# B and C rows through DRAM transfers, a reordered prelude and loop head, and the next pair's first LayerNorm, q, k and v in the preceding slot

**Profile.** How to read it: one execution, slowest core, us unless ns; L and a number is a source line. 1 busy time by engine, 2 the same in 40 slices (tenths; PEclk the granted TensorE clock), 3 DMA queues, 4 the chain that set the end, 5 groups by cost and what they waited for, 6 DMA issues and landing times.

```text
span 4978.4 us, 63142 instructions
## 1 busy us (share of the span) xinstructions
PE 3769.8 (76%) x20736; PEld 2368.9 (48%) x20736; DVE 3438.5 (69%) x5985; ACT 2091.2 (42%) x3715; POOL 600.2 (12%) x452
## 2 busy tenths in 40 slices
PE   3587778777787777778777787877878877787766
PEld 1354536454363554535445363544635545364533
DVE  3267686776867767586676867768586676867767
ACT  0243444433445343353533445343453533445343
POOL 0000202011020100202011020110202011020101
PEclk7688888887888888888888888878888888888878
DMA  4121220112111021220212111121220212201100
GB/s 90 29 32 30 31 32 11 25 30 34 29 31 25 9 34 30 32 32 4 32 30 32 32 25 24 17 34 30 32 32 4 32 30 32 32 17 20 27 3 3
DMA packets 82064, 135.62 MB, mean 27 GB/s; under 512 B 14202, under 2 KB 75794, under 8 KB 76946
## 3 DMA queue, kind: packets, MB, share of 16 engines
q1 hardware_dynamic: 81684, 130.87, 16.5%
HBM read 87.83 MB, written 42.99 MB: 26 GB/s over the span
## 4 chain that ended last, share of the span: by engine, by line
PE 50%; DVE 21%; issue 19%; ACT 7%; POOL 2%; DMA 1%; SPq 1%; DVEq 0%; POOLq 0%; ACTq 0%
PE ps_bc L709 6%; DVE sb_hst L1145 6%; PE ps_bb L755 5%; PE ps_am L574 5%; PE ps_sc L523 3%; PE ps_bc L731 2%; DVE sb_mx L977 2%; PE ps_sc L521 2%; PE ps_bc L733 2%; PE ps_bc L732 2%; DVE sb_dbu L1171 2%; PE ps_sc L550 2%; PE ps_am L576 2%; PE ps_bb L685 2%; ACT sb_tmp L1414 2%
## 5 line engine op out<-in xcount | busy, mean ns | idle before, releaser
L709 PE MATMUL ps_bc<-sb_hst,sb_ident 128*128 128x512 f32 x1024 | 573.8, 689 | 254.2 <-DVE sb_hst L1154 254.2
L1145 DVE TENSOR_TENSOR_SCAN sb_hst<-sb_da,sb_dbu 128x1024 f32<-128x1024 f32 x256 | 599.1, 2340 | 3.5 <-ACT sb_da L1512 0.2
L977 DVE TENSOR_REDUCE sb_mx<-ps_sc 128x4 f32<-128x1024 f32 (+1 forms) x384 | 459.4, 1219 | 176.2 <-PE ps_sc L523 173.7
L1414 ACT ACTIVATE sb_tmp<-ps_sc 128x768 f32<-128x768 f32 x512 | 411.6, 811 | 302.4 <-PE ps_sc L554 299.1
L1661 POOL TENSOR_TENSOR sb_nb_acc<-sb_nb_acc,sb_brow 128x512 f32<-128x512 f32 x256 | 335.6, 1311 | 1236.8 <-ACT sb_brow L1546 1236.8
L521 PE MATMUL ps_sc<-sb_mask_qk,sb_identb 128*128 128x256 bf16 (+1 forms) x768 | 298.9, 389 | 199.4 <-DVE sb_mx L977 112.4
L709 PEld LDWEIGHTS ps_bc<-sb_hst,sb_ident 128*128 128x128 f32 x1024 | 201.4, 212 | 474.3 <-DVE sb_hst L1154 325.7
L755 PE MATMUL ps_bb<-sb_down,sb_hst 128*128 128x128 f32 x2048 | 306.0, 295 | 119.0 <-DVE sb_hst L1237 106.3
L1512 ACT ACTIVATE sb_da<-sb_dt,sb_decay 128x510 f32<-128x510 f32 x512 | 338.8, 712 | 113.3 <-DVE sb_hst L1145 113.1
L523 PE MATMUL ps_sc<-sb_ks,sb_qs 72*128 72x256 bf16 (+1 forms) x2048 | 364.4, 297 | 0.0
L574 PE MATMUL ps_am<-sb_tmp,sb_vaug 128*32 128x256 f32 x2048 | 339.9, 408 | 24.8 <-ACT sb_tmp L1414 13.4
(11 more groups left out here) (220 smaller groups left out, 7245.9 us busy)
## 6 DMA issues: line engine op xcount, KB each, us to landing
part_scratch<-sb_parts SPq DMA_DIRECT2D x288, 128.0 KB, 2.4
sb_qs<-part_scratch SPq DMA_DIRECT2D x128, 256.0 KB
sb_ks<-part_scratch SPq DMA_DIRECT2D x128, 256.0 KB
sb_xin<-in_x SPq DMA_DIRECT2D x16, 256.0 KB, 2.8
sb_qs<-part_scratch SPq DMA_DIRECT2D x32, 128.0 KB
sb_ks<-part_scratch SPq DMA_DIRECT2D x32, 128.0 KB
out_y<-sb_nb_acc SPq DMA_DIRECT2D x16, 256.0 KB, 2.3
sb_da<-in_w SPq DMA_DIRECT2D x1, 1024.0 KB
```

Of the source, the lines that this page charges most:

```text
L709: last = mm(bc.buf("y")[:, d * T:(d + 1) * T], ident[:, :], hsr.buf(use)[:, j * T:(j + 1) * T], start=False, stop=(g == NCH - 1 and j == 1))
L977: V.tensor_reduce(mx[:, 2 * s + qt, h0:h0 + 2 * T // n], sc.buf(use).rearrange("p (h k) -> p h k", k=n), AX.X, ALU.max, negate=True).then_ ...
L1145: V.tensor_tensor_scan(hsr.buf(use), dar.buf(use), dbr.buf(use), 0.0, ALU.mult, ALU.add)\
L1414: A(pr.buf(use), sc.buf(use)[:, 0:768], ACT.Exp, scale=SCALE).then_inc(sc.sem_free(use), 1)
```

**Timings so far.**

| | us |
|---|---|
| median of 3 runs | 4982.6 |
| lowest and highest | 4978.48, 4984.44 |
| the profiled execution's own time | 4980.98 |
| span of the profile | 4978.4 |
| TensorE busy | 3769.8 (76%) |
| VectorE busy | 3438.5 (69%) |
| ScalarE busy | 2091.2 (42%) |
| spreading matmuls, L685, x512 | 208.8, 408 ns each |
| mean granted TensorE clock | 0.841 of full speed |

**Computes.**

```python
x = x + attn0(layernorm(x))          # 16 heads of 8, causal, rope on q and k
x = x + ffn0(layernorm(x))           # attention + top-2 of 8 experts
x = x + mamba(layernorm(x))
x = x + ffn1(layernorm(x))           # top-4 of 16 experts

# mamba, cut: 256 inner channels, 16 states
u = silu(conv(u) + conv_b)
dbc = einsum('bld,rd->blr', u, W_x)
dt_in = dbc[..., :DTR]
Bm = dbc[..., DTR:DTR + DSTATE]
Cm = dbc[..., DTR + DSTATE:]
dt = softplus(einsum('blr,dr->bld', dt_in, W_dt) + dt_bias)
dA = exp(dt[..., None] * A)
dBu = dt[..., None] * Bm[:, :, None, :] * u[..., None]
h = dA * h + dBu                     # scan over time
y = einsum('bdn,bn->bd', h, C)
```

**Patch.** Two parts. First, B and C: ScalarE copies the whole dbc product to SBUF once, one transfer writes its 32 rows to DRAM, and sixteen transfers (one each for B and C of each group, 4 KB read 128 times, 512 KB written) put them on all partitions. The spreading matmuls, the ScalarE row copies and the split into three bf16 parts are gone. The order of the prelude and of the loop's head is new: four maxima passes of the second sequence move from the prelude behind the first six score groups into chunks 0 and 1, later scores come one chunk later (none at chunk 1), and the transposes of the first attention's outputs go to the PSUM bank that held the rows. SyncE's single list of transfers is now merged from both halves. Second, the next front pair's statistics, LayerNorm, transpose, q, k and v move from the slot's head to the end of the slot before it, around the last two experts.

```diff
...
-SCORES_AT = [[6, 7], [8, 9], [10, 11], [12, 13], [14, 15]] + [[]] * (2 * NCH - 5)
-OUT_AT, NEXT_AT = 5, 8
...
+SCORES_AT = [[6, 7], [], [8, 9], [10, 11], [12, 13], [14, 15]] + [[]] * (2 * NCH - 6)
+OUT_AT, NEXT_AT = 6, 9
...
-ROWS_FIRST = [(0, k) for k in range(4)] + [(1, 0), (1, 1)]
-ROWS_AT = [[(g + 1 + d, k) for k in ((0, 1) if d else (2, 3)) if g + 1 + d < NCH] for g in range(NCH) for d in range(ND)]
...
-    return (up + smax[0] + smax[1][:2] + [("mT", a, 0)] + smax[1][2:] + [("mT", a, 1)]
-            + probs[0][:6] + [vt[0][0]] + probs[0][6:] + probs[1][:2] + [vt[0][1]] + probs[1][2:6]
-            + [vt[1][0]] + probs[1][6:] + [vt[1][1]])
+    mt = [("mT", a, s) for s in range(NSEQ)]
+    if a == 0:
+        return (up + smax[0] + mt[:1] + smax[1][:2] + probs[0][:6] + smax[1][2:4] + probs[0][6:] + smax[1][4:] + mt[1:]
+                + probs[1])
+    return (up + smax[0] + smax[1][:2] + mt[:1] + smax[1][2:] + mt[1:] + probs[0][:6] + [vt[0][0]] + probs[0][6:]
+            + probs[1][:2] + [vt[0][1]] + probs[1][2:6] + [vt[1][0]] + probs[1][6:] + [vt[1][1]])
...
+            def next_x(it):
+                for mark in counted(norm_x.at(it, 1), xbias_ready.at(it, 1)):
+                    sp.wait_ge(*mark)
+                sp.dma_start(xin[:, :, :], x_dram[it + 1]).then_inc(x_loaded.sem, 16)
+            def dbc_rows(it):
+                made, copied = counted(bb.released(it, "dbc"), dbc_out.at(it, 16))
+                sp.wait_ge(*made)
+                sp.dma_start(bc_dram[:, :], dtin[0:2 * NS, :]).then_inc(dbc_out.sem, 16)
+                sp.wait_ge(*copied)
+            def b_rows(it, g):
+                if g >= 2:
+                    read, = counted(dbr.filled(it, (g - 2, ND - 1)))
+                    sp.wait_ge(*read)
+                sp.dma_start(brow[:, g % 2, :, :],
+                             bc_dram[2 * g:2 * g + 2, :].unsqueeze(0).to_broadcast([P, 2, T]))\
+                  .then_inc(b_in[g % 2].sem, 16)
+            def c_rows(it, g):
+                read, = counted((base_ready.at(it, 1), out_stored.at(it, 0))[g] if g < 2
+                                else hsr.filled(it, (g - 2, ND - 1)))
+                sp.wait_ge(*read)
+                sp.dma_start(crow[g % 2], bc_dram[NS + 2 * g:NS + 2 * g + 2, :].unsqueeze(0).to_broadcast([P, 2, T]))\
+                  .then_inc(c_in[g % 2].sem, 16)
+            def store(it):
                 finished, = counted(acc_added.at(it, E1))
                 sp.wait_ge(*finished)
                 sp.dma_start(out_dram[it], acc[:, :, :]).then_inc(out_stored.sem, 16)
+            def together(a, b, load_next):
+                front, back = steps_of(a, b)
+                for wave in range(len(WAVES)):
+                    front(write_parts, 0, wave)
+                    front(load_stack, 0, wave)
+                back(dbc_rows)
+                back(b_rows, 0)
+                back(c_rows, 0)
+                front(maxima, 0, 0)
+                back(b_rows, 1)
+                back(c_rows, 1)
+                back(b_rows, 2)
+                back(c_rows, 2)
+                front(maxima, 0, 1)
+                if load_next:
+                    front(next_x)
+                for g in (3, 4, 5):
+                    back(b_rows, g)
+                    back(c_rows, g)
+                back(b_rows, 6)
+                front(write_parts, 1, 0)
+                back(c_rows, 6)
+                front(load_stack, 1, 0)
+                front(write_parts, 1, 1)
+                back(b_rows, 7)
+                back(c_rows, 7)
+                front(load_stack, 1, 1)
+                for n in range(NSEQ):
+                    front(maxima, 1, n)
+                back(store)
...
             def project_dt(it):
-                pe.wait_ge(*b1_ready.at(it, 1))
+                pe.wait_ge(*bb.released(it, "dbc"))
                 pe.wait_ge(*bc.emptied(it, "dt"))
                 for d in range(ND):
                     last = mm(bc.buf("dt")[:, d * T:(d + 1) * T], wdt[2 * NS:2 * NS + NDT, d * P:(d + 1) * P],
                               dtin[2 * NS:2 * NS + NDT, :], start=True, stop=True)
                 last.then_inc(bc.sem_full("dt"), 1)
-            def spread(dst, row):
-                return mm(dst, pick[:, row:row + 1].to_broadcast([NPART * 2 * NS, P]), bcp[:, :],
-                          start=True, stop=True)
-            def spread_row(it, g, k):
-                if g == 0 and k == 0:
-                    pe.wait_ge(*b2c_ready.at(it, 1))
-                    pe.wait_ge(*b3_ready.at(it, 1))
-                use = ("row", g, k)
-                pe.wait_ge(*bb.emptied(it, use))
-                spread(bb.buf(use), k // 2 * NS + 2 * g + k % 2).then_inc(bb.sem_full(use), 1)
...
-            def together(a, b):
+            def together(a, b, c):
                 front, back = steps_of(a, b)
-                back(nb_turn, "xfT", norm_a, 3)
+                start, _ = steps_of(c, None)
+                back(nb_turn, "xfT", norm_a, 2)
                 back(route, "router0", xf_ready, router0, E0)
                 back(up, 0)
-                front(x_turn, 0)
-                front(qk, 0)
                 for e in range(E0):
                     if e + 1 < E0:
                         back(up, e + 1)
                     back(down0, e)
-                    if e == 0:
-                        front(v, 0)
                 back(nb_turn, "ynT", norm_b, 0)
                 back(project_in, "u", 0)
                 back(project_in, "z", DIN)
-                for g in range(4):
+                for g in (0, 1):
                     front(max_pass, 0, 0, g)
                 back(project_x)
+                for g in (2, 3):
+                    front(max_pass, 0, 0, g)
+                back(project_dt)
                 for g in (4, 5):
                     front(max_pass, 0, 0, g)
-                back(project_dt)
+                front(max_turn, 0, 0)
                 for g in (0, 1):
                     front(max_pass, 0, 1, g)
-                front(max_turn, 0, 0)
                 back(start_y)
+                for g in range(6):
+                    front(attend, 0, 0, g)
                 for g in (2, 3):
                     front(max_pass, 0, 1, g)
-                back(spread_row, 0, 0)
-                back(spread_row, 0, 1)
-                for g in (4, 5):
-                    front(max_pass, 0, 1, g)
-                front(max_turn, 0, 1)
-                back(spread_row, 0, 2)
-                back(spread_row, 0, 3)
-                for g in range(6):
-                    front(attend, 0, 0, g)
-                    if 1 <= g <= 2:
-                        back(spread_row, 1, g - 1)
                 for c, (g, d) in enumerate(chunks):
-                    for row in ROWS_AT[c][:1]:
-                        back(spread_row, *row)
+                    if c == 1:
+                        for g in (4, 5):
+                            front(max_pass, 0, 1, g)
+                        front(max_turn, 0, 1)
                     for n in SCORES_AT[c]:
                         front(attend, 0, n // (H // 2), n % (H // 2))
-                    for row in ROWS_AT[c][1:]:
-                        back(spread_row, *row)
                     if c == OUT_AT - 1:
                         front(values_turn, 0, NSEQ - 1, 1)
                     if c == OUT_AT:
...
+                    if e == E1 - 1:
+                        start(x_turn, 0)
+                        start(qk, 0)
                     back(down1, e)
...
+                start(v, 0)
...
+            def stats_x(it):
+                dve_x.begin()
+                dve.wait_ge(*x_loaded.at(it, 16))
+                statistics(it, 0, dve_x, xin, st_x, mv_x, ve_x, var_x)
+                dve_x.end()
+            def apply_x(it):
+                apply(it, 0, xin, xn, mv_x, rstd_x, rstd_s_x, norm_x)
...
-            def split_bc(it):
-                dve.wait_ge(*b1_ready.at(it, 1))
-                V.tensor_tensor(bcr[:, :], bb.buf("dbc")[0:2 * NS, :], bcp[0:2 * NS, :], ALU.subtract)\
-                    .then_inc(bb.sem_free("dbc"), 1)
-                dve.wait_ge(*b2_ready.at(it, 1))
-                V.tensor_tensor(bcp[4 * NS:6 * NS, :], bcr[:, :], bc2[:, :], ALU.subtract).then_inc(b3_ready.sem, 1)
...
-            def together(a, b):
+            def together(a, b, c):
                 front, back = steps_of(a, b)
+                start, _ = steps_of(c, None)
                 dve_a.begin()
                 dve_b.begin()
-                if a is not None:
-                    dve.wait_ge(*x_loaded.at(a, 16))
-                front(stats_a, 0, xin)
-                front(apply_a, 0, xin, xn)
                 back(split_x, "xfT", xfl_ready)
                 back(logits0)
                 back(route0)
...
                 back(convolve)
                 for g in range(4):
                     front(maximum, 0, 0, g)
-                back(split_bc)
+                back(softplus_x)
                 for g in (4, 5):
```

(124 more changed lines are left out.)

119 lines of the change are left out of this document (66 added, 53 removed).

**Effect.** New time over old: 0.9836, so faster.

The changed kernel takes 4901.64 us (median of four executions, 4887.08 to 4911.2) against 4982.31 us before (median of four, 4978.48 to 4984.44): ratio 0.9836, 95% interval 0.9811 to 0.9862, 81 us less. The profiled execution has a span of 4909.4 us. The executions of the changed kernel lie 0.5% apart, those of before 0.1%.

What follows compares the result with a forecast made beforehand. The order of the engines' lists, no single engine, was taken to bound a slot. 3 (head) + 4.5 (loop) - 1 (DMA) = 6.5 us a slot, 98 us in 15, about 5 in the last: 4880 us, range 4800 to 4975.

Steps and rivals of the forecast that it cites:

- TensorE and VectorE gain room in the early chunks: Early chunk loop: TensorE 45.2 and VectorE 41.3 of 53 us busy, so both gain; within the loop's 4.5 us.
- The loop gives 4.5 us a slot before DMA: Chunk loop: 32 matmuls of 0.41 us and their copies disappear, giving 4.5 us a slot before the DMA cost.
- 1 us a slot is lost to DMA beside the second attention's stacks: Late loop: 3.5 us spreads, two per 9.4 us chunk pair, fit except beside these stacks; 1 us a slot off.
- The first gated sum comes 5 us earlier relative to the start of its MLP: Slot's head, 8-expert MLP: with the front work gone, its first sum starts about 5 us earlier relative to its start.
- The last expert is pushed back by about 2 us, so 3 us net: Slot's end: LayerNorm on VectorE and the copy ahead of the last tanh delay that expert about 2 us; net about 3.
- The gap of 5.36 us: TensorE's wait ahead of the last expert, 5.36 us, which the moved matmuls were to fill partly.
- The ends: Outside the 15 slots with both halves: about 5 us gained in the last slot; no figure for the start.
- The new order of steps: Prelude and loop head: four maxima stand behind VectorE's wait; first scan up by some 3 us; no separate price.
- VectorE's wait of 6.63 us: Loop's head: VectorE's wait for the first six score groups, 6.63 us, was to stay in some form.
- The way to the other side: Chunk loop: spreads queue behind stacks, maxima transfers behind spreads; each pair waits, 8 us a slot lost, 5100 us; slower 0.15.

Runs made afterwards that it cites:

- Mamba part: Changed kernel with the next pair's LayerNorm, q, k and v put back at the slot's head; transfers and new order stay: 4922.44 us, ratio 0.9881.
- head part alone: Kernel before with only the next pair's LayerNorm, transpose, q, k and v moved to the end of the preceding slot: 4944.86 us, ratio 0.9918.

**Why the prediction was right in the sum, and where its steps were off.**

The forecast was 4880 us and faster, with a range of 4800 to 4975; the kernel took 4901.6 us for 4982.3, 81 us less where 102 were forecast. Three steps were off by 1.4 to 2.3 us a slot, not all in one direction, and that they nearly cancelled was luck: 6.5 us a slot were forecast (3 from the head, 4.5 from the loop, 1 lost to DMA) and 5.3 measured. The slot was 0.7 us ahead at the convolution, gained 6.3 us more up to the scan of chunk 11, lost 2.4 us up to that of chunk 15, and gained 0.7 us behind it.

**The main cause.** The Mamba part with its transfers gives most of the gain, 59 of the 81 us when it is put in alone. The transfers took a chain of hand-overs out of the chunk loop. Each of 32 rows in each of 16 slots was a matmul of 0.41 us that had to wait until ScalarE had emptied one PSUM bank, and a copy of 0.60 us that had to wait for that matmul, in lists that are worked off in order; the first attention's scores on TensorE and its exponents on ScalarE stood behind these waits. The list by lines of the kernel before shows them (busy, mean ns | idle before): TensorE was idle for 125.0 us ahead of the row matmuls, and ScalarE waited 399 us (188.0, 114.1 and 96.9) for them.

```profile
L685 PE MATMUL ps_bb<-sb_bcp,sb_pick 96*128 96x512 bf16 x512 | 208.8, 408 | 125.0 <-ACT sb_brow L1502 63.6 <-ACT sb_x_yn L1502 37.5 <-ACT sb_nb_acc L1502 23.9
L1502 ACT ACTIVATE sb_brow<-ps_bb 128x512 f32<-128x512 f32 x256 | 152.6, 596 | 191.4 <-PE ps_bb L685 188.0
L1502 ACT ACTIVATE sb_nb_acc<-ps_bb 128x512 f32<-128x512 f32 x128 | 76.3, 596 | 115.8 <-PE ps_bb L685 114.1
L1502 ACT ACTIVATE sb_x_yn<-ps_bb 128x512 f32<-128x512 f32 x128 | 76.1, 595 | 99.6 <-PE ps_bb L685 96.9
```

What they cost was measured on a common base, the kernel with transfers, moved head and the old order of steps (4890.2 us): the 32 matmuls put back without use cost 39 us, the 32 copies nothing, both together, not coupled, 31 us, and both with their mutual waits 95 us. So about 64 of the 95 us are the waits and about 31 the engines' time; the coupled kernel's ten executions lie 32 us apart, and its fastest, at 4962.7 us, would put the waits at 42. The real row work cost less than the idle one, 51 us: the kernel with the moved head alone gains 40.5 us on the kernel before, the base 91.2. One reason is that the transfers have a price of their own, the wait for the last B rows (36 us over the run in the base), which stays in when the idle rows are put back. Taking that wait out of the changed kernel gave 15 us and not 36, so the rest of the difference between 51 and 95 is open, and the shares of 64 and 31 hold for the idle rows. The split of B and C into three parts was not isolated. The rest of the gain of the whole change is the moved LayerNorm, q, k and v: 40 us by itself on the kernel before, and 21 us on top of the Mamba part (4922.4 to 4901.6).

**TensorE and VectorE gain room in the early chunks**: this named the right place by the wrong quantity, and left out ScalarE. Room by itself was worth about a third of what the idle rows cost. TensorE was 45 of 53 us busy there and ScalarE 36 of 53, and the idle copies, 319 us over the run, were absorbed whole; what cost time was that TensorE and ScalarE waited for each other at fixed places of their lists.

**The loop gives 4.5 us a slot before DMA**: the mechanism was right and the term too small. At the scan of chunk 11, the first mark inside the loop with equal work done, the slot is 6.3 us further ahead than at the convolution (7.0 less 0.7).

**1 us a slot is lost to DMA beside the second attention's stacks** (its loads of q and k): too small, and the place was right. VectorE waited 37.1 us in all, in 15 slots, for the B rows of the last group. They were issued at 1888.81, and VectorE could go on at 1899.20, 10.4 us later, where the median spread landed in 3.7: they stood behind four stack loads of 256 KB and three writes of 128 KB, issued in the 4 us before them. The Trainium skill, page "DMA: Bandwidth & Descriptors", section "Queues, rings and completion order", says that the transfers of one issuing engine share one ring on each DMA engine, and that each ring is consumed in order; these landings agree. With these rows issued ahead of the loads the wait went away, and 18.5 us of waits for the stacks came in its place; the kernel took 4885.7 us, 15 to 16 us less with overlapping intervals.

**The first gated sum comes 5 us earlier relative to the start of its MLP**: right. From the transpose that opens the MLP to that sum it was 18.7 us (1747.06 to 1765.80) and is 13.3 us (1735.50 to 1748.76), 5.5 us less.

**The last expert is pushed back by about 2 us, so 3 us net**: the step that failed. The last expert's matmuls start 4.7 us later within the slot (10.05 us after its opening mark for 5.32), and the next MLP's transpose 4.2 us later, so the first gated sum gains 1.3 us in that slot, 1.1 on average, and not 3. Of the 4.7 us, 1.0 is VectorE's, as the LayerNorm stands ahead of the expert's own input there (ready 6.2 us after the mark for 5.2), which the prediction had named. The other 3.7 us are TensorE's: the transpose waited 3.44 us for that LayerNorm, and the q and k matmuls behind it held TensorE for 5.2 us, the first pairs at 1.9 us, the later ones at 1.0, past the time at which the expert's input was ready. The gap of 5.36 us had little room for them, since for 3.44 us of it their input was not ready either. That the head part alone still gave 2.8 us a slot comes for half of it from a second stretch: between the finished y and the last MLP's sum it takes 28.4 us for 29.9. Its last part, from router to sum, took 12.5 us for 13.7 in the slots shown, with the same steps and a mean granted clock of 0.81 for 0.75. In the whole change that last part takes 12.5 us in some slots and 14.6 in others (clock 0.78 and 0.62), which is where part of this gain is lost. That the clock makes the difference is not shown: one slot of the whole change took 12.5 us at a mean of 0.69, less than the 13.7 at 0.75. Why the slots differ was not tested.

**The ends.** The sum gave the last slot 5 us without a reason and said nothing of the first. The last got 1.0 us longer. The first, which runs an attention front with no Mamba to cover it, got 9.4 us longer, and 7.2 of these are not there with the old order of steps; two waits of TensorE for the transfers of the maxima, 2.5 and 5.6 us, stand there. So 80 us of the 15 slots became 69 us in the profiled pair.

**The new order of steps** got no price of its own. The prediction said that the first scan moves up by some 3 us and that VectorE's wait of 6.63 us stays in some form: the scan moved up by 6.2 us, and the wait is 1.75 us. The order was not needed all the same: with the old one the kernel took 4890.2 us against 4901.6, intervals overlapping. The new one starts the scan 4.0 us earlier than the old (93.6 for 97.6), mostly by putting maxima passes behind it, and it makes TensorE wait for the transfers of the maxima, 61.9 us in 22 waits.

**The way to the other side**, spreads and small transfers queueing so that each pair of chunks waits, happened once a slot, at 2.4 us, and not in each pair: two spreads of 3.7 us fit into the 9.4 us of a pair. The small transfers of the maxima did not queue behind the spreads: they landed in 1.4 us, the slowest in 2.3, and TensorE waited for them because the new order leaves it less work between the maxima and the scores that need them.

**What to carry to other kernels.**

A small job that passes through one PSUM bank from one in-order engine to the next can cost more by its waits than by its time: here, for idle rows, 64 us for the waits and 31 for the work. Idle copies of such a job, put back on one engine, on both, and on both with their waits, tell the three apart. Work moved into a gap must have its input ready at the gap's beginning, and what stands behind it in the engine's list moves back by its full length. In one queue of transfers, a small piece that the next step waits for goes ahead of bulk loads, as far as the bulk has slack; here that gave 15 us, with overlapping intervals.

**What the runs showed of the hardware that was not expected.**

- Gains of separate parts did not add. 40 and 59 us gave 81, and the slots' lengths bunch at 293.5, 297.0 and 300.4 us across the kernels: the kernel before has 13 of its 15 at 300.3 or 300.4, the head part alone has nearly all at 297, the one with the old order has 11 at 293.5 to 293.8 and three at 296.8 to 297.0. One stretch of the same steps, from router to the last MLP's sum, took 12.5 us at a mean granted clock of 0.69, 0.78 or 0.81, 13.7 at 0.75 and 14.6 at 0.62, so its mean clock alone does not set its time. What makes the slots fall on one length or another is open.
- A 4 KB piece of DRAM spread over 128 partitions, 512 KB written, landed in 3.7 us, and the late loop moved 128 GB/s beside the stacks without slowing VectorE's instructions: the scan took 2340 ns on average in both kernels.
